# Sparse graph layers on one core: turned one-hot order, one row-select comparison a unit in layer 1, 14 score blocks ahead

**Trace summary.** How to read it: one execution, slowest core, us unless ns; L and a number is a source line. 1 busy time by engine, 2 the same in 40 slices (tenths; PEclk the granted TensorE clock), 3 DMA queues, 4 the chain that set the end, 5 groups by cost and what they waited for, 6 DMA issues and landing times.

```text
span 2945.7 us, 98841 instructions
## 1 busy us (share of the span) xinstructions
PE 2586.4 (88%) x36445; PEld 2126.0 (72%) x36446; DVE 2135.6 (72%) x7070; ACT 1667.7 (57%) x3638; POOL 2119.7 (72%) x2040
## 2 busy tenths in 40 slices
PE   3889999999999999997699999999999999847888
PEld 3677777777777777776478888887887888714444
DVE  6688888888888888885257777777776776525555
ACT  1355555555555555555067666676676766634554
POOL 6777777777777777773777777777777777557750
PEclk8799999999999999999599999999999999957999
DMA  6522111222112112121522222222222222211434
GB/s 139 68 51 54 50 50 50 54 51 54 50 49 53 50 51 52 50 51 38 147 55 75 62 62 69 62 69 69 61 69 62 69 69 62 56 48 52 138 123 175
DMA packets 185714, 200.28 MB, mean 68 GB/s; under 512 B 103512, under 2 KB 142386, under 8 KB 185234
## 3 DMA queue, kind: packets, MB, share of 16 engines
q0 software_dynamic: 65024, 133.10, 17.9%
q1 hardware_dynamic: 120210, 60.75, 7.5%
HBM read 155.19 MB, written 38.51 MB: 66 GB/s over the span
## 4 chain that ended last, share of the span: by engine, by line
PE 51%; POOL 14%; DVE 14%; issue 11%; ACT 8%; DMA 1%; DVEq 1%; SPq 0%; ACTq 0%; POOLq 0%
PE py L733 15%; POOL arena L632 14%; PE win L712 8%; PE win L745 7%; PE py L745 6%; DVE stages L1384 4%; PE pt L772 3%; ACT arena L1043 3%; PE pm L722 3%; DVE arena L1362 2%; DVE temps L1426 2%; PE py L933 2%; PE pt L924 2%; ACT stages L1037 1%; PE win L942 1%
## 5 line engine op out<-in xcount | busy, mean ns | idle before, releaser
L632 POOL DMA_INDIRECT arena<-in_L_rec_E,idx_ring x916 | 1045.7, 1142 | 311.3 <-issue 262.2
L632 POOL DMA_INDIRECT arena<-h_scratch,idx_ring x916 | 881.1, 962 | 319.3 <-issue 314.7
L1384 DVE TENSOR_SCALAR stages<-arena,stages 128x128 f32<-128x128 f32 x2700 | 767.7, 363 | 431.3 <-PE py L745 207.5
L733 PE MATMUL py<-gnat,arena 128*32 128x128 f32 x21600 | 762.4, 280 | 87.3 <-ACT arena L1043 74.0
L733 PEld LDWEIGHTS py<-gnat,arena 128*32 128x32 f32 x21600 | 555.3, 111 | 190.2 <-ACT arena L1043 133.6
L1030 ACT ACTIVATE arena<-pm,stages 128x512 f16<-128x512 f32 (+1 forms) x756 | 484.4, 641 | 230.0 <-PE pm L722 197.4
L745 PE MATMUL win<-stages 128*128 128x128 f32 x3600 | 550.1, 295 | 48.3 <-DVE stages L1384 47.1
L1037 ACT COPY stages<-py 128x512 f32<-128x512 f32 (+1 forms) x756 | 407.6, 539 | 296.2 <-PE py L733 228.8
L745 PEld LDWEIGHTS win<-stages 128*128 128x128 f32 x3600 | 453.2, 196 | 151.5 <-issue 125.1
L1362 DVE TENSOR_SCALAR arena<-arena 128x128 f32<-128x128 f32 x1840 | 498.8, 365 | 60.5 <-PE win L712 46.9
L1043 ACT ACTIVATE arena<-arena,stages 128x512 f32<-128x512 f16 (+1 forms) x756 | 513.0, 679 | 1.2 <-issue 1.2
(11 more groups left out here) (221 smaller groups left out, 2205.4 us busy)
## 6 DMA issues: line engine op xcount, KB each, us to landing
scores<-stages SPq DMA_DIRECT2D x24, 768.0 KB, 3.6
arena<-in_L_rec_E,idx_ring POOLq DMA_INDIRECT x916
arena<-h_scratch,idx_ring POOLq DMA_INDIRECT x916
h_scratch<-temps SPq DMA_DIRECT2D x24, 256.0 KB, 2.4
small<-in_L_rec_E SPq DMA_DIRECT2D x24, 256.0 KB
g_scratch<-temps SPq DMA_DIRECT2D x24, 256.0 KB
scores<-arena SPq DMA_DIRECT2D x8, 768.0 KB, 3.5
arena<-g_scratch,cidx POOLq DMA_INDIRECT x100, 2.5
```

The costliest lines, as they stand in the source:

```text
L632: nc.gpsimd.indirect_dma_start(dst, None, src, bass.IndirectOffsetOnAxis(ap=index, axis=0)).then_inc(s, 16)
L733: last = mm(brow_ps[at, c * D:(c + 1) * D], oh[:, c * P + j * TILE:c * P + (j + 1) * TILE], gnat_b[:, min(b % CH * LANES + j, BLK - 1), :] ...
L1384: v.tensor_scalar(bsel[:, u % 2, c, :], iota, brow[:, at], bval[:, at], ALU.is_equal, ALU.mult).then_inc(bsel_ready, 1)
```

**Old kernel.**

| quantity | before |
|---|---|
| median of three executions | 2946.95 us (2946.82 to 2967.44) |
| profiled execution: time, span | 2947.68 us, 2945.7 us |
| busy PE, PEld | 2586.4 (88%), 2126.0 (72%) |
| busy DVE, ACT, POOL | 2135.6 (72%), 1667.7 (57%), 2119.7 (72%) |
| chain that ended last, by engine | PE 51%; POOL 14%; DVE 14%; issue 11%; ACT 8% |
| 120 to 700 us (layer 1): PE, DVE, ACT, POOL busy | 534.76, 503.07, 327.06, 459.31 of 580 |
| 1520 to 2100 us (layer 2): the same | 541.50, 431.04, 390.03, 440.72 of 580 |
| 1300 to 1360 us (layer 1, last period, no sorting): the same | 57.47, 39.13, 39.70, 42.77 of 60 |
| POOL waits for ACT's index copies, whole span | 53.6 us, 76 times |

**Reference program.**

```
N, D, B, L, NNZ = 12500, 128, 512, 50, 200000
def spmm(h):
    return segment_sum(adj_val[:, None] * h[adj_col], adj_row, num_segments=N)   # adj_row is sorted
h = acc = E
for _ in range(2):
    h = l2norm(spmm(h))
    acc = acc + h
G = acc / 3                                       # N x D
seq_hidden = G[items], picked by alias_inputs     # B x L x D
hs = masked mean of seq_hidden over L
nh = tanh(concat(pos, seq_hidden) @ w1)
nh = sigmoid(nh @ glu1_w.T + glu1_b + (hs @ glu2_w.T)[:, None, :])
sess = sum over L of (nh @ w2 * mask) * seq_hidden
scores = (12 * l2norm(sess)) @ l2norm(G).T        # B x N
```

**Change tried.**

- In layer 1 one `tensor_tensor` comparison makes the row selects of a whole unit (3 or 4 blocks of 128 columns) from two SBUF operands, both broadcast; the edge values are no longer multiplied in. There `copy_rows` multiplies them in, with one ScalarE instruction a block, where one copy a unit moved the rows. Layer 2 keeps the old forms.
- In both layers ScalarE makes the one-hots of the next unit ahead of the move of this unit's rows, and the one-hots have two buffers. Across the boundary of two periods the order stays.
- `AHEAD` goes from 5 to 14: of the 20 score blocks of a batch that are not held back, 14 and not 5 are computed in the last four slots of its own pass, and 6 and not 15 beside the next batch.

```diff
@@ -146,7 +146,7 @@
         rowrel = take(COLUMNS)
         val = take(COLUMNS)
         col = take(COLUMNS).bitcast(I32)
-        oh = take(CU * P)
+        oh = take(2 * CU * P).rearrange("p (k c) -> p k c", k=2)
         iota = take(P)
         dist = take(CU * P // 2).bitcast(F16)
         place_f = take(P)
@@ -474,7 +474,7 @@
 
         STAGES = LQ + 2
         SELECT_SLOT = 8
-        AHEAD = 5
+        AHEAD = 14
         HELD = 5
         DVE_HELD = 2
         assert 2 * SELECT_SLOT >= STAGES and SELECT_SLOT < LQ
@@ -730,7 +730,7 @@
                 for c, b in enumerate(chunks(u)):
                     for j in range(LANES):
                         at = slice(j * TILE, (j + 1) * TILE)
-                        last = mm(brow_ps[at, c * D:(c + 1) * D], oh[:, c * P + j * TILE:c * P + (j + 1) * TILE],
+                        last = mm(brow_ps[at, c * D:(c + 1) * D], oh[:, u % 2, c * P + j * TILE:c * P + (j + 1) * TILE],
                                   gnat_b[:, min(b % CH * LANES + j, BLK - 1), :], start=True, stop=True,
                                   tile_position=(0, j * TILE))
                 last.then_inc(brow_gathered, 1)
@@ -1034,20 +1034,26 @@
                 n = len(chunks(u)) * P
                 act.wait_ge(brow_gathered, t + 1)
                 act.wait_ge(bsummed, t + (1 if u == 0 else 0))
-                nc.scalar.copy(brows[:, u % 2, 0:n], brow_ps[:, 0:n]).then_inc(brow_ready, 1)
+                if layer:
+                    nc.scalar.copy(brows[:, u % 2, 0:n], brow_ps[:, 0:n]).then_inc(brow_ready, 1)
+                else:
+                    for c, b in enumerate(chunks(u)):
+                        at = slice(c * D, (c + 1) * D)
+                        last = nc.scalar.mul(brows[:, u % 2, at], brow_ps[:, at], bval[:, bass.ds(i * CHUNKS + b, 1)])
+                    last.then_inc(brow_ready, 1)
 
             def one_hots(layer, i, u):
                 t = i * UNITS + unit_at(layer, u)
                 n = len(chunks(u)) * P
                 act.wait_ge(dist_done, t + 2)
-                nc.scalar.activation(oh[:, 0:n], dist[:, 0:n], ACT.Relu, bias=plus_one[:, 0:1], scale=-1.0
+                nc.scalar.activation(oh[:, u % 2, 0:n], dist[:, 0:n], ACT.Relu, bias=plus_one[:, 0:1], scale=-1.0
                                      ).then_inc(oh_ready, 1)
 
             def unit(layer, i, u, final):
                 if u + 1 < UNITS:
                     distances(layer, i, u + 1)
+                    one_hots(layer, i, u + 1)
                     copy_rows(layer, i, u)
-                    one_hots(layer, i, u + 1)
                 elif not final:
                     distances(layer, i + 1, 0)
                     copy_rows(layer, i, u)
@@ -1379,10 +1385,16 @@
             def block_selects(layer, i, u):
                 t = i * UNITS + unit_at(layer, u)
                 dve.wait_ge(bsummed, t + (1 if u == 0 else 0))
-                for c, b in enumerate(chunks(u)):
-                    at = bass.ds(i * CHUNKS + b, 1)
-                    v.tensor_scalar(bsel[:, u % 2, c, :], iota, brow[:, at], bval[:, at], ALU.is_equal, ALU.mult
-                                    ).then_inc(bsel_ready, 1)
+                if layer:
+                    for c, b in enumerate(chunks(u)):
+                        at = bass.ds(i * CHUNKS + b, 1)
+                        v.tensor_scalar(bsel[:, u % 2, c, :], iota, brow[:, at], bval[:, at], ALU.is_equal, ALU.mult
+                                        ).then_inc(bsel_ready, 1)
+                else:
+                    n, b = len(chunks(u)), chunks(u)[0]
+                    v.tensor_tensor(bsel[:, u % 2, 0:n, :], iota.unsqueeze(1).broadcast_to([P, n, W]),
+                                    brow[:, bass.ds(i * CHUNKS + b, n)].unsqueeze(2).broadcast_to([P, n, W]), ALU.is_equal
+                                    ).then_inc(bsel_ready, n)
 
             def sort_columns(n):
                 ecol = col[:, bass.ds(part_col(n, 0), EDGES)]
```

**Predicted.** The prediction took GpSimd's gathers to pace both layers: 2947 + 88 (layer 1) - 8 (4 us at each layer's end) - 8 (sessions) = 3019. It predicted 3018 us, range 2965 to 3055.

**Outcome.** Change in run time: -0.63%.

The changed kernel takes 2927.77 us (median), the kernel before 2947.89 beside it: ratio 0.9937, interval 0.9922 to 0.9952. It is 20 us faster. The profiled executions differ as much: spans 2945.7 and 2925.5 us.

| stretch | before | after | difference |
|---|---|---|---|
| to the end of the last gather of layer 1 | 1358.7 us | 1309.9 us | -48.8 |
| from there to the first gather of layer 2 | 40.4 | 42.6 | +2.2 |
| first to last gather of layer 2 | 1160.0 | 1160.8 | +0.8 |
| from there to the first session gather | 34.0 | 32.0 | -2.0 |
| first session gather to the end | 352.6 | 380.2 | +27.6 |

What follows compares the result with a forecast made beforehand.

Steps and rivals of the forecast that it cites:

- The new comparisons lengthen GpSimd's gathers by 128 us, its waits of 40 us take up a part, and layer 1 becomes 88 us slower: Layer 1: 378 row selects in the harmful form add 128 us to GpSimd; its 40 us of waits go first, leaving +88.
- GpSimd paces both layers: Both layers: 916 gathers a layer run nearly back to back; GpSimd waits 24.7 of 800 us and 3.7 of 700.
- Two-input instructions hold up a gather until they end: Gathers starting during a tensor_tensor with both inputs in SBUF end 0.81 us or so after that instruction's end.
- those that stand alone: Layer 1: 208 new comparisons, each delaying a gather by 0.15 us on average.
- those ahead of sorting instructions: Layer 1, 10 of 21 units of 17 periods: 170 comparisons lengthen a blocked stretch by some 0.57 us each.
- Fewer score blocks behind the last gather, 8 us: Sessions: 9 fewer score blocks left behind the last gather, 3 x 0.387 us each, of which 8 us count as saved.
- The rival of the forecast: Comparisons miss the gathers' sensitive moment; 40 us of GpSimd waiting and 8 of sessions vanish: 2899 us; faster by over 1%: 0.09.

**Why the prediction was wrong.**

The forecast was 3018 us, slower by 70; measured were 2928, faster by 20. The main cause of the measured outcome lies in layer 1, which became 49 us shorter: GpSimd's gathers were lengthened by 33 us less, where the forecast had 128 us more, and GpSimd waited 16 us less, because TensorE's path, which had set the pace in the later half, became faster with them. The score blocks ahead gave 20 to 27 us back; without them the kernel took 2906 us.

What GpSimd spent in layer 1 beyond its 916 undisturbed gathers, in the profiled executions:

| kernel | gathers lengthened by | waited beyond 0.30 us of issue | last gather ended at |
|---|---|---|---|
| before | 184.6 us | 17.4 | 1358.7 |
| the full change | 151.6 | 1.9 | 1309.9 |
| turned order alone | 161.0 | 29.6 | 1347.1 |
| comparison and edge values alone | 118.2 | 79.4 | 1353.9 |
| full change, a comparison a block | 129.5 | 29.2 | 1315.0 |
| full change, 5 score blocks ahead | 139.9 | 13.5 | 1309.8 |

1. **"The new comparisons lengthen GpSimd's gathers by 128 us, its waits of 40 us take up a part, and layer 1 becomes 88 us slower": this step failed.** The new comparisons cost 32 us of lengthening, but that at other instructions fell by more, and the sum went from 185 down to 152 us. The 40 us of waits counted the 0.30 us of issue in each; beyond it GpSimd waited 17.4 us, and 16 of these went. In the forecast's own sum layer 1 changes by -33 - 16 = -49 us, not by +88.

2. **"GpSimd paces both layers": half right, and the other half decides what each part is worth.** For layer 2 it held: first to last gather took 1160.0 us before, 1160.8 after, 1160.6 with the turned order alone. For layer 1 a mean over the layer hid two regimes. The slack of the indices (from their copy's end to the first gather that uses them) was 14 to 22 us in the second period and 2.0 at its lowest in the ninth of 18; from the tenth on it was 0.8 in every period. Up to there GpSimd set the pace. From there on TensorE's path did: a period took 71 to 73 us, though undisturbed gathers need 48 x 1.24 = 59.5 and their lengthening about 10. Of the 49 us, 17 were gained in the first nine periods (627.7 to 610.9 us), where GpSimd never waited, so by less lengthening alone; 32 came behind them, where less lengthening without a faster TensorE only turns into waits. The comparison and the edge values alone show that: 66 us less lengthening, 62 more waiting. After the change a period took 65 to 70 us and both engines were near the same pace: in two traces with the same code of layer 1 the slack reached 0.8 us only in the last period and already in the fourteenth, and the layer ended within 0.1 us of the same time.

3. **What made TensorE's path faster.** Two waits lay on it: for the row selects of VectorE (29.4 of 800 us) and for the one-hots behind the move of the rows (18.5). Before, each of the 17 long waits for row selects came with a fall of the granted clock to 1.2 GHz: its mean was 0.95 between 300 and 1300 us, then 1.00. The forecast left this out. Each part of the change alone keeps one half of the trouble. With the turned order alone the wait for row selects rose to 37.1 us, the clock stayed at 0.96, and layer 1's last gather came 11.7 us earlier. With the comparison and the edge values alone the clock was 1.00, but the wait for one-hots rose to 75.3 us, and the last gather came 4.8 us earlier, with nothing to see in the total. With both, the clock was 1.00 and TensorE's waits were in sum what they had been (53.9 of 800 us, 52.8 before): 48.8 us, three times the sum of 16.5. That the clock is what TensorE gained is read from these rows; no run changed the clock by itself.

4. **"Two-input instructions hold up a gather until they end": that happens, but not at each of a run of them, and how often they meet a gather was wrong.** After the change a gather that started 0.37 us into such an instruction of 0.69 us took 1.13 us: it ended 0.81 us behind that instruction's end.

```profile
1032.18 0.69 DVE L1460 TENSOR_TENSOR temps<-arena,eslot 128x512 f32<-128x512 f32 x1
1032.55 1.13 POOL L632 DMA_INDIRECT arena<-in_L_rec_E,idx_ring  x1 [0.30 <-issue]
1032.79 0.36 DVE L1462 TENSOR_TENSOR small<-small,gnat 128x200 f32<-128x200 f16 x1
```

   The Trainium skill, SBUF — State Buffer, "Who interferes with whom", says that a VectorE instruction with two SBUF inputs contends with a GpSimd instruction that reads SBUF; the trace agrees. The same section infers that `tensor_tensor` doesn't stall descriptor generation; the issue of a gather, which reads its indices from SBUF too, was held here all the same, and the trace doesn't tell which of its two parts waited. The new comparisons lengthened gathers by 32 us where they were the one that ended last; predicted were 128, of which 31 for those that stand alone. The other 97, for those ahead of sorting instructions, did not come. The forecast took a run of such instructions for one closed block, and an even chance for where in it a gather starts. In the rows above the gather passed between the sorting instructions L1460 and L1462. Of the gathers that started during the first of such a pair, 46 of 48 were held beyond it before, 5 of 74 after the change. So lengthening at these sorting pairs fell from 95 to 47 us (13 more lay at a copy right behind a pair), and that of all gathers of layer 1 from 185 to 152, with 378 more such instructions. Before, gathers started mostly 0.07 to 0.24 or 0.45 to 0.52 us into the instruction and were held, after mostly at 0.32 and passed; but at 0.18 they were held before and passed after. That the change shifted the starts is seen; why a gather passes isn't settled.

5. **Removing the harm did not make it faster.** With block comparisons of one SBUF input, gathers were lengthened by 130 us in layer 1, 22 less than with the full change, and GpSimd waited 29 us instead of 1.9; the layer ended 5 us later. Of the relief of VectorE, dropping the multiplication by the edge value is one half (0.28 to 0.23 us a block) and the wide instruction the other (to 0.18); with the first half alone the clock was 1.00 too.

6. **"Fewer score blocks behind the last gather, 8 us": wrong in sign.** 14 score blocks ahead alone cost 27 us (20 of them between the first session gather and the end of the profiled execution), and taking them out of the full change gave 22. Nine blocks more in a batch's last slots made them 6 to 8 us longer; the slots beside the last two batches, with nine fewer, took 63 and 37 us where they had taken 59 and 37, at a clock of 0.76 and 0.82 instead of 0.94 and 1.00. The blocks had filled gaps between dependent steps, at 2.4 GHz for most of the time. That the clock alone took the saving back is the reading of those rows; a kernel with filler work in the gaps wasn't tried. The sessions of the full change took 27.6 us more than before, with the blocks ahead alone 20. The rest isn't the blocks': with all of the change but 5 blocks ahead they took 360.4 us, before 352.6 with the same code there, and the difference lies in the first batch, at a clock of 0.68 instead of 0.85. Why the sessions came out so behind the changed layers is open.

The rival of the forecast, 2899 us, had GpSimd's waits of 40 us vanish, no harm from the comparisons and 8 us saved in the sessions. That the kernel with 5 score blocks ahead took 2906 us is near it by luck: 16 us of waits vanished, the larger part was less lengthening, and the blocks ahead cost time.

**What to carry to other kernels.**

When two engines are both near their limit, look at the slack between them period by period, not at the mean over the stage: the one that paces may change half way. Two waits on one path hide each other: test them together before judging either alone, and compare the clock as well as the waits. When two instruction streams repeat in step, an average over all starts can miss how often they meet, even in sign. Work that fills the gaps of a chain costs little where it is; moved to a full stretch it costs all of its time, and the gaps it leaves can lower TensorE's clock.

**What the runs showed of the hardware.**

- A gather issue of GpSimd of 0.94 us was lengthened to the end of a VectorE `tensor_tensor` with two SBUF inputs plus 0.81 us, over runs of such instructions to 2.7 us in many cases and to 4.4 and 5.0 at most; `tensor_scalar` on SBUF and `tensor_tensor` with one input in PSUM left it at 0.94 or within 0.1 us of it.
- Whether a gather was held over one such instruction or over four went with when it started, though not with that alone, and the pattern repeated from period to period.
- A `tensor_scalar` comparison of 128 columns took 0.28 us of VectorE with a second operation and a second scalar operand, 0.23 without; as one `tensor_tensor` over 3 or 4 such blocks it took 0.18 us a block.
- In layer 1, all 17 waits of TensorE of 1.8 to 2.7 us for row selects came with a fall of its granted clock to 1.2 GHz; in the traces without such waits it stayed at 2.4 GHz from 100 us to the end of layer 1's gathers.
- TensorE took 35.2 us of busy time at a clock of 0.82 for less work than it did in 34.1 at 1.00.
